# Three stacked dynamic filters on 8 cores: the second operator's sums by quadrants on TensorE, with repeated spreads

### Which function is being tuned?

```python
sf = einsum('bchw,kc->bkhw', x, Ws) + bs        # then normalised over the 9 taps
cf = relu(x.mean((2, 3)) @ W1.T + b1) @ W2.T + b2   # then normalised over the 9 taps
out = sum(patch[t] * cf[:, :, t] * sf[:, t:t+1] for t in range(9))

# layer 0
y = x + conv3x3(leaky_relu(ddf_0(x)), Wc) + bc
# layer 1
result = y + ddf_2(relu(ddf_1(y)))
```

### Which lines change?

- In the 15 shared tiles of the second operator, all items (tap 6, tap 5 with 4, tap 7, tap 8, POOL's total) are added by PE with 64x64 matmuls, as in the third operator; POOL makes four additions a tile instead of five, and DVE writes tap 8 to a slot of its own and no longer into `acc`.
- In those tiles after the first, the spreads of positions 4, 5 and 7 are issued three, two and two times.
- The last tile of the second operator: POOL makes all four additions instead of three; DVE adds tap 7 to tap 8 instead of two additions of its own; its activation is split, half of it on ACT and half on DVE.
- The activation of each shared tile is four of 64x512 instead of one of 128x1024.
- The filter matmul of the second operator's shared tiles moves from position 7 to 6; the channel filter's hidden matmul moves from position 7 to 8; in the split tile ACT squares earlier; in the first operator ACT rounds the middle part before `leaky`.

```diff
-ADDS_SHARED = ((TOTAL, 1), (5, 2), (TOTAL, 3), (5, 4), (TOTAL, 5))
 ADDS_ITEMS = ((TOTAL, 1), (TOTAL, 2), (5, 4), (TOTAL, 3))
-ADDS_LAST = ((TOTAL, 1), (5, 2), (TOTAL, 3))
-ADDS_DVE = ((5, 4), (TOTAL, 5))
-SLOTS_2 = {**SLOTS, 8: 9}
+SLOTS_ITEMS = {**SLOTS, 8: 9}
-ITEMS_SAME = {6: KEPT, 8: 6}
+ITEMS_SAME = {1: {8: 6}, 2: {6: KEPT, 8: 6}}
+ITEMS_END = (5, TOTAL, 8)
 ITEMS_NEXT = {0: 5, 1: 7, 2: 8, 3: TOTAL}
-SEED = 8
-FILT_SHARED = (7, 7, 5)
+FILT_SHARED = (7, 6, 5)
+REPEATS = {4: 3, 5: 2, 7: 2}
...
-                if ddf == 1:
-                    nc.scalar.activation(window(img_b, place(1, i), 1, 1),
-                                         flat(prod[:, par, :] if alone(ddf, i) else acc[:]), ACT.Relu,
-                                         accum_out=sums[:, ds(i, 1)]).then_inc(tile_done, 1)
+                if ddf == 1 and alone(ddf, i):
...
+                elif ddf == 1:
+                    for half in range(1 if i == TILES - 1 else HALVES):
+                        h = slice(half * C, (half + 1) * C)
+                        for chunk in range(2):
+                            op = nc.scalar.activation(
+                                window(img_b[h], place(1, i), 1, 1)[:, chunk * TROWS // 2:(chunk + 1) * TROWS // 2, :],
+                                flat(acc[chunk * C:(chunk + 1) * C, half * BANK:(half + 1) * BANK]), ACT.Relu,
+                                accum_out=sums[h, ds(2 * i + chunk, 1)])
+                    op.then_inc(tile_done, 1)
...
+                if ddf == 0:
+                    round_middle(m + 2)
                 if ddf == 0 and i > 0:
                     leaky(im, i - 1, 1 - par)
...
-                if ahead(ddf, i, 2, more):
+                if ddf and ahead(ddf, i, 2, more):
                     round_middle(m + 2)
                 if unscaled(im, ddf, i):
                     round_low(m + 2)
+                    square(m + 3, ddf)
                     deviation(im, ddf)
...
-                def last_adds():
+                def last_add():
...
+                    nc.vector.tensor_tensor(out=dst, in0=dst, in1=prod[:, SLOTS_ITEMS[7], :],
+                                            op=ALU.add).then_inc(dve_sum_step, 1)
+                def last_half():
+                    dve.wait_ge(acc_ready, im * (2 * TILES - EARLY) + TILES - EARLY)
+                    for chunk in range(2):
+                        op = nc.vector.scalar_tensor_tensor(
...
+                            in0=flat(acc[chunk * C:(chunk + 1) * C, BANK:2 * BANK]), scalar=0.0,
...
+                            op0=ALU.max, op1=ALU.mult,
+                            accum_out=sums[C:P, 2 * (TILES - 1) + chunk:2 * (TILES - 1) + chunk + 1])
...
-                for chunk in range(2):
+                times = REPEATS.get(pos, 1) if ddf == 1 and i > EARLY else 1
+                for chunk in (0, 1) * times:
                     c = slice(chunk * P // 2, chunk * P // 2 + FILTERS)
                     mm = nc.tensor.matmul(spread[(par + pos) % 2][:, chunk * BANK:(chunk + 1) * BANK],
...
-            def accumulate_item(im, i, par, item):
+            def accumulate_item(im, ddf, i, par, item):
+                opens = item == (6 if ddf == 1 else KEPT)
+                if opens:
+                    pe.wait_ge(tile_done, finished(im, ddf) + i)
...
+                        if ddf and not alone(ddf, i) and pos in ITEMS_SAME[ddf]:
+                            accumulate_item(im, ddf, i, par, ITEMS_SAME[ddf][pos])
...
-                            take_middle(n + 2, hidden_of)
+                            take_middle(n + 2)
+                        if pos == 8 and (unscaled(im, ddf, i) or ddf == 2 and more and i == CF_STEP):
+                            pe.wait_ge(low_ready, n + 3 + PRIMED)
+                            channel_hidden((im + 1) * DDFS if ddf == 2 else im * DDFS + ddf)
```

More of the change, by code:

```diff
@@ L189, in ddf_stack_kernel @@
         bcol = sb("bcol", [P, DDFS])
-        sums = sb("sums", [P, TILES])
+        sums = sb("sums", [P, 2 * TILES])
         x_sums = sb("x_sums", [P, PIECES])
@@ L265, in ddf_stack_kernel @@
         dve_sum_step = sem("dve_sum_step")
+        half_done = sem("half_done")
         acc_ready = sem("acc_ready")
@@ L310, in adds @@
         def adds(im, ddf, i):
-            if (ddf, i) == (1, TILES - 1):
-                return ADDS_LAST
             if unscaled(im, ddf, i):
@@ L317, in adds @@
                 return ADDS_LIGHT
-            return ADDS_OWN if alone(ddf, i) else ADDS_ITEMS if ddf == 2 else ADDS_SHARED
+            return ADDS_OWN if alone(ddf, i) else ADDS_ITEMS
         def light(ddf, i):
@@ L324, in slots_of @@
         def slots_of(ddf, i):
-            return SLOTS_LIGHT if light(ddf, i) else SLOTS_0 if alone(ddf, i) else SLOTS_2 if ddf == 2 else SLOTS
+            return SLOTS_LIGHT if light(ddf, i) else SLOTS_0 if alone(ddf, i) else SLOTS_ITEMS
         def gathered(ddf, i):
@@ L510, in image_body @@
                         sp.wait_ge(tile_done, finished(im, 2))
+                        sp.wait_ge(half_done, im + 1)
                         halo(img_b, halo_b)
@@ L666, in finish @@
                     act.wait_ge(acc_ready, im * (2 * TILES - EARLY) + (ddf - 1) * TILES + i + 1 - EARLY)
-                if ddf == 1:
-                    nc.scalar.activation(window(img_b, place(1, i), 1, 1),
-                                         flat(prod[:, par, :] if alone(ddf, i) else acc[:]), ACT.Relu,
-                                         accum_out=sums[:, ds(i, 1)]).then_inc(tile_done, 1)
+                if ddf == 1 and alone(ddf, i):
+                    nc.scalar.activation(window(img_b, place(1, i), 1, 1), flat(prod[:, par, :]), ACT.Relu,
+                                         accum_out=sums[:, ds(2 * i, 1)]).then_inc(tile_done, 1)
+                elif ddf == 1:
[7 more added lines that the diff above has]
+                    op.then_inc(tile_done, 1)
                 else:
@@ L756, in step @@
                     round_low(m + 2)
-                if (third := ahead(ddf, i, 3, more)):
+                if (third := ahead(ddf, i, 3, more)) and not unscaled(im, ddf, i):
                     square(m + 3, third[0])
@@ L1035, in conv_store @@
                     op.then_inc(conv_stored if odd else even_stored, 1)
-                def last_adds():
+                def last_add():
                     dve.wait_ge(product_ready, (im * PER_IMAGE + 2 * TILES) * TAPS + PRIMED)
[L1041 to L1049, removed]
+                    dst = prod[:, SLOTS_ITEMS[8], :]
+                    nc.vector.tensor_tensor(out=dst, in0=dst, in1=prod[:, SLOTS_ITEMS[7], :],
[4 more added lines that the diff above has]
+                        op = nc.vector.scalar_tensor_tensor(
+                            out=window(img_b[C:P], place(1, TILES - 1), 1, 1)
+                            [:, chunk * TROWS // 2:(chunk + 1) * TROWS // 2, :],
+                            in0=flat(acc[chunk * C:(chunk + 1) * C, BANK:2 * BANK]), scalar=0.0,
+                            in1=ones[chunk * C:(chunk + 1) * C, 0:TCOLS].unsqueeze(1)
+                            .to_broadcast([C, TROWS // 2, TCOLS]),
+                            op0=ALU.max, op1=ALU.mult,
+                            accum_out=sums[C:P, 2 * (TILES - 1) + chunk:2 * (TILES - 1) + chunk + 1])
+                    op.then_inc(half_done, 1)
+                    dve.wait_ge(half_done, im + 1)
                 for ddf in range(DDFS):
@@ L1080, in step @@
                                 dst = flat(prod[:, par, :])
-                            elif not own and ddf == 1 and tap == SEED:
-                                dst = flat(acc[:])
                             else:
@@ L1100, in step @@
                                 dve.wait_ge(tile_done, finished(im, 1) + i - 1)
[L1101 to L1106, removed]
                             dve.wait_ge(spread_ready, n * TAPS + pos + 1)
@@ L1170, in image_body @@
                     if ddf == 1:
-                        last_adds()
+                        last_add()
+                        last_half()
             normalise(1, 0)
@@ L1234, in take_high, with take_middle @@
                                  skip_group_check=True).then_inc(high_out, 1)
-            def take_middle(m, hidden_of=None):
+            def take_middle(m):
                 pe.wait_ge(middle_ready, m + 1)
-                if hidden_of is not None:
-                    channel_hidden(hidden_of)
                 nc.tensor.matmul(normed, lhsT=minus[:], rhs=parts[:, 1, :], start=False, stop=True,
@@ L1264, in sum_piece @@
                     mm.then_inc(x_summed_pe, 1)
[L1266 to L1270, removed]
             def spread_filter(im, ddf, i, par, pos, tap):
@@ L1302, in add_item @@
                 return mm
-            def accumulate_item(im, i, par, item):
+            def accumulate_item(im, ddf, i, par, item):
+                opens = item == (6 if ddf == 1 else KEPT)
+                if opens:
```

(27 more changed lines are left out.)

### What does the profiler show before the change?

One profiled execution on the slowest core, in us unless ns is written; L12 is line 12 of the kernel. 1 busy time (PEld: TensorE's weight loads), 2 busy tenths in 40 slices (PEclk: granted clock), 3 DMA queues, 4 the chain that ended last, 5 costly groups with the idle time before them and its releaser, 6 DMA issues.

```text
span 1502.6 us, 20741 instructions; the slowest of 8 cores (1496.8 to 1502.6 us)
## 1 busy us (share of the span) xinstructions
PE 1332.0 (89%) x7507; PEld 374.9 (25%) x7507; DVE 1386.2 (92%) x1372; ACT 600.0 (40%) x1416; POOL 1285.8 (86%) x554
## 2 busy tenths in 40 slices
PE   6788999979999979999988899998799999899997
PEld 3222222213322222222222222222132222222221
DVE  4799999988999989999999999998999999799997
ACT  4444444452333323455434443445333332333331
POOL 0599999969999967887779999997899998588877
PEclk9899999989999999999989999999899999899999
DMA  8200000011223324555410000000122233233342
GB/s 246 69 17 25 18 26 17 26 31 45 70 67 76 78 75 153 184 178 185 127 71 17 25 17 26 17 26 17 45 69 67 73 81 72 85 111 111 115 123 94
DMA packets 130206, 111.79 MB, mean 74 GB/s; under 512 B 79704, under 2 KB 117624, under 8 KB 130104
## 3 DMA queue, kind: packets, MB, share of 16 engines
q1 hardware_dynamic: 130104, 110.46, 25.2%
HBM read 51.06 MB, written 58.98 MB: 73 GB/s over the span
## 4 chain that ended last, share of the span: by engine, by line
DVE 27%; issue 27%; POOL 26%; PE 17%; ACT 2%; DMA 1%; DVEq 0%; SPq 0%; POOLq 0%; ACTq 0%
POOL prod L587 26%; DVE prod L1124 19%; PE acc L1299 5%; PE spread L1289 4%; DVE spread L1124 4%; PE acc L1363 2%; PE p_chain L1213 2%; DVE prod L1017 2%; DMA img_a<-in_x 1%; PE acc L1268 1%; PE p_chain L1204 1%; DVE img_a L1033 1%; ACT img_b L696 1%; PE acc L1218 1%; DVE p_norm L860 0%
## 5 line engine op out<-in xcount | busy, mean ns | idle before, releaser
L587 POOL TENSOR_TENSOR prod<-prod 128x1024 f32<-128x1024 f32 x550 | 1285.6, 2364 | 209.7 <-DVE prod L1124 106.5
L1124 DVE SCALAR_TENSOR_TENSOR prod<-img_a,cf,spread 128x1024 f32<-128x1024 f32 x521 | 644.8, 1275 | 43.5 <-PE spread L1289 36.2
L1289 PE MATMUL spread<-filters,wcopy 54*128 54x512 bf16 x1944 | 385.2, 393 | 129.5 <-DVE prod L1124 63.1
L1124 DVE SCALAR_TENSOR_TENSOR prod<-img_b,cf,spread 128x1024 f32<-128x1024 f32 x324 | 396.0, 1275 | 17.1 <-PE spread L1289 15.1
L1363 PE MATMUL acc<-img_b,wconv 64*64 64x512 f32 (+3 forms) x1728 | 339.6, 608 | 0.0
L1289 PEld LDWEIGHTS spread<-filters,wcopy 54*128 54x128 bf16 x1944 | 96.1, 93 | 684.5 <-issue 378.4
L1268 PE MATMUL acc<-prod,consts_a 128*128 128x512 f32 x360 | 203.1, 651 | 9.9 <-POOL prod L587 6.7
L1299 PE MATMUL acc<-prod,consts_a 64*64 64x512 f32 x1440 | 195.6, 615 | 1.0 <-DVE prod L1124 1.0
L614 ACT ACTIVATE rstd<-p_chain,consts_a 128x256 f32<-128x256 f32 x108 | 51.2, 474 | 252.9 <-PE p_chain L1213 252.9
L629 ACT ACTIVATE parts<-p_norm 128x256 bf16<-128x256 f32 x108 | 41.4, 384 | 246.4 <-DVE p_norm L860 246.4
L696 ACT ACTIVATE img_b<-prod 64x512 f32<-64x512 f32 x144 | 91.2, 633 | 34.6 <-POOL prod L587 32.9
(11 more groups left out here) (107 smaller groups left out, 793.8 us busy)
## 6 DMA issues: line engine op xcount, KB each, us to landing
parts_dram<-parts SPq DMA_DIRECT2D x108, 192.0 KB, 1.9
y_dram<-img_a SPq DMA_DIRECT2D x36, 512.0 KB, 4.2
kept<-y_dram SPq DMA_DIRECT2D x36, 512.0 KB, 5.0
result_dram<-result SPq DMA_DIRECT2D x36, 512.0 KB, 5.7
img_a<-in_x SPq DMA_DIRECT2D x20, 772.0 KB, 8.1
filters<-parts_dram SPq DMA_DIRECT2D x216, 54.0 KB
img_a<-in_x SPq DMA_DIRECT2D x4, 869.0 KB, 7.6
wconv<-in_wconv SPq DMA_DIRECT2D x1, 288.0 KB, 7.9
```

The source lines that it names most:

```text
L587: nc.gpsimd.tensor_tensor(out=dst, in0=dst, in1=prod[:, slots[tap], :], op=ALU.add).then_inc(sum_step, 1)
L1124: nc.vector.scalar_tensor_tensor(out=dst, in0=patch, scalar=cf[:, min(ddf, 1), tap:tap + 1], in1=flat(spread[buf][:]), op0=ALU.mult, op1=A ...
L1289: mm = nc.tensor.matmul(spread[(par + pos) % 2][:, chunk * BANK:(chunk + 1) * BANK], lhsT=wcopy[c, tap, :], rhs=filters[c, par, :], start= ...
```

### How fast was the old version?

| | |
|---|---|
| time, median of 3 runs | 1504.03 us (1503.29 to 1517.57) |
| the profiled execution's own time | 1504.35 us |
| its span on the slowest core | 1502.6 us |
| busy: PE, DVE, ACT, POOL | 1332.0, 1386.2, 600.0, 1285.8 us |
| spans of the 8 cores | 1496.8 to 1502.6 us |
| mean granted PE clock of the cores | 0.973 to 0.979 |

### Did it help?

Slower: a run takes 1.5% more time than it did.

The changed kernel takes 1527.66 us (median; 1521.9 to 1529.77 without one run in which a whole die was slower) against 1504.34 us before: a ratio of 1.0147, 95% interval 1.0134 to 1.0161. It is slower by about 22 us. The profiled execution took 1521.9 us, its span on the slowest core (core 1) 1520.1 us; the cores lie between 1511.1 and 1520.1 us, far wider apart than the 6 us of before, with mean granted clocks of 0.968 to 0.977.

The account below looks back on a forecast made before the run. The second operator's shared tiles were taken as paced by GpSimd (11.72 us a tile), VectorE close behind. Tiles save 2 us and the operator's end 5.6: 1504.0 - 2 - 5.6 = 1496.4, predicted 1496 us, range 1486 to 1505.

Parts of the forecast that it names:

- load a tile hardly moves: Second operator's shared tiles: repeated spreads fill TensorE's slack, a 64x64 sum costs about half a full one, so its load stays.
- These tiles take the pace of the third operator: Second operator's shared tiles: 11.65 us instead of 11.72, 0.07 us less a tile, about 2 us over 14 tiles and two images.
- the repeated spreads fall where TensorE has slack: Second operator's shared tiles: spreads issued more than once fit TensorE's slack, so its load a tile hardly moves.
- The named way to slower: Shared tiles: four-piece activation holds ScalarE 3.1 us instead of 1.2, VectorE waits 0.7 us in each of 28 tiles: 1516 us.
- The end of the second operator: Second operator's end: pooled sum at about 550.4 instead of 553.20, 2.8 us sooner, 5.6 us over two images.
- the addition on VectorE: Second operator's end: VectorE makes one addition, 1.2 us, with no GpSimd backlog.
- the 1.1 us forecast: Second operator's end: about 1.1 us of matmuls follow VectorE's addition, ahead of two half activations.
- The split tile: counted zero: Split tile: later hidden matmul costs about 1.5 us, against 2 us waits the earlier square may shorten; counted zero.
- The first operator was forecast unchanged: First operator: bound by GpSimd with six or seven additions a tile, so the middle part ahead of leaky is worth about nothing.

### Why was the prediction wrong?

The change was forecast to save 8 us (1496 us, range 1486 to 1505) and cost about 22: 1527.7 against 1504.3 us, a ratio of 1.0147. On the slowest core of the two profiled executions it cost 17.5 us: 11 by falls of PE's granted clock, 8 by tiles that are longer at full clock too, 7 by the first tile and the first shared tile of the second operator, less 7 won at its end and 1.6 in the first operator. "The 13 tiles" are those in which PE shares the sums, behind the first such tile; a position is a place in a tile's order of nine taps.

**The main cause: PE's clock falls in the shared tiles of the second operator.** The step that failed is the one that took PE only as an engine with slack: a quadrant sum costs half, its "load a tile hardly moves", so nothing changes. The prices were right. One item took two rows of 1.12 us as full matmuls and takes one of 1.09 us by quadrants; with five items instead of three and four extra spread pairs, PE is busy 139.0 us in 13 tiles at full clock, against 142.4 before. What was missed is where it stands. Before, PE's sums of 1.12 us stood behind most positions and its two waits in a tile were 0.31 and 0.36 us. Now all sums stand at position 8 and at 0 to 3, and from 5 to 8 PE waits 0.71, 0.23 and 0.37 us; the granted clock then drops from 1.00 to 0.50 (the lower level, 1.2 GHz) in some tiles, the sum behind it takes 1.97 instead of 1.09 us, and the tile takes 13.6 instead of 12.0 us. Core 1 had 7 such tiles: 165.5 and 157.5 us for 13 tiles where core 3 without a fall in them had 156.0 and 155.9, so 11 us of its 17.5. That the falls come from PE's idle stretches is shown three ways. With every spread written once, about half the tiles had falls and the kernel took 1532.5 us, though a tile at full clock got shorter (11.65 us). With the filter matmul one position later (from 6 to 7) and not one matmul more or less, nearly every tile had a fall and it took 1547.6 us. With the gaps filled by matmuls that nothing waits for, none of the 13 tiles had one on any core and it took 1508.7 us. Why one tile has a fall and its neighbour with the same waits has none stays open.

The quadrant form alone does not bring the falls. The third operator adds by the same quadrant matmuls with every spread written once, and its clock is 1.00 from 590 to 740 us in both kernels. Its tiles have a sum of 1.09 us between PE's waits (changed kernel, core 1):

```profile
660.39 0.39 PE L1294 MATMUL spread<-filters,wcopy 54*128 54x512 bf16 x2 [0.35 <-DVE prod L1135]
...
661.90 1.09 PE L1304 MATMUL acc<-kept,consts_a 64*64 64x512 f32 x8
...
663.96 0.39 PE L1294 MATMUL spread<-filters,wcopy 54*128 54x512 bf16 x2 [0.44 <-DVE prod L1135]
```

The Trainium skill, "TensorE: Matmul & The Clock Gate", section "A second HAM failure mode: psum-queue depth-cycling", tells of a kernel in which PE idles briefly but often between groups of matmuls and the clock oscillates between its two levels. The trace agrees: in the tiles with a fall PE's waits are 0.71, 0.23 and 0.37 us, and the granted clock goes from 1.00 to 0.50.

**"These tiles take the pace of the third operator", 11.65 us.** The pace exists: it is what tiles at full clock took once every spread was written once. The changed kernel has 11.99 at full clock, because the step "the repeated spreads fall where TensorE has slack" failed: the threefold spread at position 4 signals only when its third pair is done, and VectorE waits 0.25 us for it in each tile. With this the 13 tiles take 156 us at full clock against 151.4 and 152.4 before, 8 us more over both images, where 2 us less had been forecast. The repeats could not simply be moved behind it: with four repeats at position 5 a tile took 12.26 us, with five there 12.47.

**The named way to slower.** The prediction's strongest adverse case was that the activation in four pieces frees the accumulator late and PE stands at the opening sum. In the changed kernel it does not: 0.2 us are left. It came true with the spreads of position 5 written four or five times: PE waits 0.43 us for ScalarE there, and a tile takes 0.6 and 0.8 us more than with no repeats, where 0.7 us had been priced. The danger was rightly seen, but the clock, the larger one, was not named.

**The end of the second operator: right in kind, near in size by luck.** The pooled sum was forecast 2.8 us sooner in each image. The interval over the end went from 23.3 to 21.0 and from 24.6 to 19.8 us, 7.1 in all where 5.6 were forecast. In the second image:

```profile
1294.50 2.23 DVE L1051 TENSOR_TENSOR prod<-prod 128x1024 f32<-128x1024 f32 x1
1295.69 2.17 PE L1304 MATMUL acc<-prod,consts_a 64*64 64x512 f32 x16 [1.22 <-POOL prod L586]
1297.93 0.69 DVE L1058 SCALAR_TENSOR_TENSOR img_b<-acc,ones 64x512 f32<-64x512 f32 x1 [1.21 <-PE acc L1304]
...
1299.42 0.19 DVE L925 TENSOR_REDUCE pooled<-sums 128x1 f32<-128x36 f32 x1
```

From the last product's end (1294.46) to the pooled sum are 5.0 us, as in the first image; in the kernel before it was 6.8 us in the first image and 8.4 in the second, so the pooled sum comes 1.8 and 3.4 us sooner, 5.2 in all against the forecast 5.6. The first image shows what the change is worth at full clock: 1.8 and not 2.8. The term that was too small is the addition on VectorE, 2.23 us and not 1.2. It ran beside GpSimd's last addition, which ended at 1295.64, and beside DMA at a share of 1.00. In the kernel before, the first of VectorE's two additions, likewise beside both, took 2.14 us and the second, beside neither, 1.22; no run tells the two apart. The matmuls behind the addition took the 1.1 us forecast: of the two items in the row of 2.17 us the first ran while VectorE was still adding.

The second image's 3.4 us hold a fall of the clock in the kernel before. There the same twelve matmuls took 5.55 us in the first image and 7.11 in the second (window, its us, busy us and count of PE, PE's weight loads, DVE, ACT and POOL, then the granted clock and the DMA share):

```profile
546.47:552.02 5.55, 5.55 (x12) 2.11 (x12) 3.34 (x2) 0.00 (x0) 1.03 (x1) 1.00 0.66 151
1272.03:1279.14 7.11, 7.11 (x12) 2.83 (x12) 3.68 (x2) 0.00 (x0) 1.38 (x1) 0.76 0.77 211
```

The other 1.9 us of the 7.1 are 0.9 up to the last product's end and 1.0 behind the pooled sum, where the stretch takes 6.8 us where the clock stays up and about 8 us where it falls, in both kernels; core 1 had such falls in both images before and in one of the two after. On average over the eight cores the end went from 23.8 and 23.5 to 20.7 and 20.5 us, 6.1 in all.

**The split tile: counted zero, measured +1.6 and +2.6 us.** The prediction set the channel filter's later hidden matmul (1.5 us) against waits that an earlier square might shorten. The hidden matmul behind position 8's spread makes VectorE wait 2.1 us for it, and no gain of the earlier square shows: VectorE's wait for the next spread was 1.1 us before and is 1.7 now. With the hidden matmul alone put back, the tile takes 22.9 and 24.0 us on core 3, where the changed kernel's core 3 has 24.8 and 25.7.

**The first shared tile: not in the prediction, +1.9 and +1.3 us.** The tap-8 product used to go into the accumulator and VectorE alone stood for the last convolution group; now PE opens the accumulator and stands for it, with all spreads behind it (core 1, second image):

```profile
1123.02 1.09 PE L1304 MATMUL acc<-prod,consts_a 64*64 64x512 f32 x8 [1.66 <-DVE img_a L1043]
```

No run took this wait away, so its share is read from the trace only. Another part is measured: with the filter matmul back at position 7 this tile takes 14.8 and 14.5 us at full clock instead of 15.4 and 15.0, so its move to position 6, which keeps falls away in the later tiles, costs 0.6 and 0.5 us here. The first operator was forecast unchanged, and changed by 1.6 us in both images together; the cores of one execution of the kernel before differ by 1 to 2 us in it.

By its ratio the kernel lost 22 us, in the profiled executions 17.5. The other executions, at 1525.6 and 1529.8 us, may have had more falls; no trace of them shows it.

### What carries over to other kernels?

Halving the price of an engine's work is only safe once one has looked at where its idle time will then lie: read PE's waits tile by tile, not its busy share, and look at the granted clock of single tiles on every core, since the time is that of the slowest core. Filler matmuls belong where neither their own signal nor a chain behind them is awaited. In this kernel, against 11.65 us with none, a tile at full clock took 11.99 us with a threefold spread at position 4, 12.26 with a fourfold one at position 5, and 11.83 with the filler at positions 5 (the doubled filter matmul), 6 and 7. A tile-by-tile list of distances of one instruction that comes once a tile separates such causes better than any sum.

### What did the runs show of the hardware?

- Two kernels with the same matmuls in the same tiles, differing by one position of a group of 0.64 us, ran at granted clocks of 0.88 (core 2) and of 0.94 and 1.00 (cores 1 and 3) in the same 13 tiles (176.0 against 165.5 and 156.0 us).
- Whether a tile has a fall differs from core to core in one execution: none in the first image's 13 on cores 3 and 7, six on core 1.
- An addition of two products on VectorE took 1.22 us by itself and 2.14 to 2.48 us beside one of GpSimd with DMA at a share of 1.00.
- Eight 64x64 float32 matmuls on four quadrants took 1.09 us where the full 128x128 ones took 2 x 1.12 us for the same sum. The Trainium skill, "TensorE: Matmul & The Clock Gate", section "The mechanism", says that matmuls on different tiles of the array overlap; the trace agrees, as eight of about 0.6 us each fit into 1.09.
